# Expert layers on tokens sorted by their pair of experts, instead of every expert on every token

## What was changed

The tokens are held in two halves of 4096, and each layer is done in one phase per half: eight phases. Ahead of a phase the half's tokens are sorted by the pair of experts they chose: VectorE counts and ranks them, and GpSimd scatters the token rows to a place in DRAM with 32 indirect DMAs of 128 rows of 544 bytes. A phase then has eight blocks of 512 sorted tokens with two experts each, and five extra slots for blocks in which more than two experts are needed: 21 slots, 168 in all. Each slot's weights come from DRAM, where prepared weights were put (a prepared expert is 921 KB), by an expert number that is read into a register. Routing of the next phase is done in slots 4 to 8 of a phase. In `down`, two of the four slices keep the three fp32r products, and the other two become one fp32 matmul each. ScalarE makes one gelu per slice, and VectorE copies the high part of the two split slices. `finish` reads the expert output from DRAM.

The core of the diff:

```diff
+NPHASES = 2 * LAYERS
+GTILES = TILES // 2
+GBLOCKS = GTILES // CHUNK
+PAIRS = [(0, 1), (0, 2), (0, 3), (1, 3), (1, 2), (2, 3)]
+CLASSES = len(PAIRS)
+HOLDS = [(0, 1, 2), (0, 3, 4), (1, 4, 5), (2, 3, 5)]
+EXTRAS = CLASSES - 1
+GROUPS_OF = EXTRAS + GBLOCKS
+GSLOTS = EXTRAS + 2 * GBLOCKS
+NSLOTS = NPHASES * GSLOTS
+NBLOCKS = NPHASES * GROUPS_OF
+NPLAN = 2 * GBLOCKS + 2 * EXTRAS
...
+SPLIT = 2
+WPART = 2 * FF + 2 * SPLIT * C
+WTAIL = (FT - SPLIT) * C
+WOFF = 8
+WREST = WTAIL + WOFF
+WROW = WPART + WREST
+WB = 4
+PREPARE = [9, 12, 16, 19]
 WEIGHT_SCALE = 2.0 ** 14
...
+        m, r = divmod(s, GSLOTS)
+        j = r if r < EXTRAS else EXTRAS + (r - EXTRAS) // 2
+        return m * GROUPS_OF + j, 0 if r < EXTRAS else (r - EXTRAS) % 2
...
+            def store_weights(w):
+                sp.wait_ge(prepared, w + 1)
+                sp.dma_start(d_w[w, :, 0:WPART], parts[w % 2][:].bitcast(F32)).then_inc(w_out[w % 2], 16)
+                sp.dma_start(d_w[w, :, WPART:WPART + WTAIL],
+                             w2_raw[w % 2][:, SPLIT:FT, :].rearrange("p f c -> p (f c)")).then_inc(w_out[w % 2], 16)
+                sp.dma_start(d_w[w, :, WPART + WTAIL:WROW], offs[w % 2][:]).then_inc(w_out[w % 2], 16)
...
+            def load_slot(s):
+                n, k = block_of(s)
+                m = phase(n)
+                g, l = m % 2, m // 2
+                col = 2 * GBLOCKS + n % GROUPS_OF if real(n) < 0 else k * GBLOCKS + real(n)
+                if s % GSLOTS == 0:
+                    sp.wait_ge(plan_ready, m + 1)
+                    for p in range(2):
+                        sp.wait_ge(w_out[p], 48 * (l + 1) * EXPERTS // 2)
+                wait(sp, yT_ready, s - WB + 1)
+                w = planned(g, col, EXPERTS - 1)
+                src = d_w[ds(w + l * EXPERTS, 1)].rearrange("o p n -> p (o n)")
+                sp.dma_start(wr[s % WB][:].bitcast(F32), src[:, 0:WPART]).then_inc(w_in[s % WB], 16)
+                sp.dma_start(wf[s % WB][:], src[:, WPART:WROW]).then_inc(w_in[s % WB], 16)
+            def load_rows(n):
+                m = phase(n)
+                g, b = m % 2, real(n)
+                wait(sp, xh_ready, n - 2)
+                if b < 0:
+                    b = planned(g, 2 * GBLOCKS + EXTRAS + n % GROUPS_OF, GBLOCKS - 1)
+                src = d_rows[ds(b * CHUNK + g * GTILES, CHUNK)]
+                sp.dma_start(row[n % 3][:], src.rearrange("t p c -> p t c")).then_inc(row_in[n % 3], 16)
+            def load_stage(m):
+                g = m % 2
+                sp.wait_ge(scattered, 16 * GTILES * (m + 1))
+                sp.dma_start(stage[g][:], d_rows[g * GTILES:(g + 1) * GTILES].rearrange("t p c -> p t c"))\
+                    .then_inc(stage_in[g], 16)
...
+            for s in range(NSLOTS):
+                n, k = block_of(s)
+                m, r = divmod(s, GSLOTS)
+                if r == 0:
+                    sp.wait_ge(plan_ready, m + 1)
+                    load_stage(m)
+                    load_rows(n)
+                    load_rows(n + 1)
+                if k == 0 and phase(n + 2) == m:
+                    load_rows(n + 2)
+                load_slot(s)
...
+            def scatter(q):
+                g = q % 2
+                pool.wait_ge(idx_ready, q + 1)
+                for t in range(GTILES):
+                    nc.gpsimd.indirect_dma_start(d_rows.rearrange("t p c -> (t p) c"),
+                                                 bass.IndirectOffsetOnAxis(idx[g][:, t:t + 1], 0),
+                                                 stage[g][:, t, :], None).then_inc(scattered, 16)
...
+            def send_home(m):
+                g = m % 2
+                pool.wait_ge(home_ready, g + 1)
+                for b in range(GBLOCKS):
+                    pool.wait_ge(y_taken, m * GSLOTS + EXTRAS + 2 * b + 2)
+                    for t in range(b * CHUNK, (b + 1) * CHUNK):
+                        nc.gpsimd.indirect_dma_start(d_y.rearrange("t p c -> (t p) c"),
+                                                     bass.IndirectOffsetOnAxis(home[g][:, t:t + 1], 0),
+                                                     stage[g][:, t, 0:C], None).then_inc(y_out, 16)
...
-                    if f < HALF:
-                        kept = nc.scalar.activation(hs[0][:, e % 2, f, :], U[f], ACT.Gelu,
-                                                    bias=bias[:, e * FT + f:e * FT + f + 1])
-                    kept.then_inc(h_ready, 1)
-
...
+                    bias = wf[s % WB][:, WTAIL + f:WTAIL + f + 1]
+                    if f < SPLIT:
+                        nc.scalar.activation(h[:, f, :], U[f], ACT.Gelu, bias=bias).then_inc(h_ready, 1)
+                    else:
+                        nc.scalar.activation(hf[:, s % 2, f - SPLIT, :], U[f], ACT.Gelu, bias=bias).then_inc(h_ready, 1)
...
+            def norm(n):
+                m = phase(n)
+                g, b, c = m % 2, real(n), share[n % 6]
+                x = row[n % 3]
+                dve.wait_ge(row_in[n % 3], 16 * (n // 3 + 1))
                 wait(dve, xh_ps, n)
...
+                    for k in range(2):
+                        last = nc.vector.tensor_tensor(prod[:, k], x[:, :, COL_SHARE:COL_SHARE + EXPERTS],
+                                                       chosen[g][:, k, :, b].unsqueeze(1)
+                                                       .to_broadcast([P, CHUNK, EXPERTS]), ALU.mult)
+                    last.then_inc(prod_ready, 1)
+                    dve.wait_ge(prod_ready, n + 1)
+                    nc.vector.reduce_sum(c[:], prod[:], axis=AX.X).then_inc(share_ready, 1)
...
-                    if k == 1:
-                        nc.vector.tensor_copy(hs[0][:, e % 2, tiles], h[:, tiles]).then_inc(h_high, 1)
-                        dve.wait_ge(h_high, EXPERTS * n + e + 1)
-                    nc.vector.tensor_tensor(hs[1][:, e % 2, tiles], h[:, tiles], hs[0][:, e % 2, tiles],
-                                            ALU.subtract).then_inc(h_low[k], 1)
...
+            def low(s):
+                dve.wait_ge(h_ready, FT * s + SPLIT)
+                wait(dve, yT_ps, s - 1)
+                nc.vector.tensor_copy(hs[0][:, s % 2], h[:]).then_inc(h_high, 1)
+                dve.wait_ge(h_high, s + 1)
+                nc.vector.tensor_tensor(hs[1][:, s % 2], h[:], hs[0][:, s % 2], ALU.subtract).then_inc(h_low, 1)
...
+            def add(s):
+                n, k = block_of(s)
+                m = phase(n)
+                g, b, c = m % 2, real(n), share[n % 6]
+                if s % GSLOTS == 0:
+                    dve.wait_ge(stage_in[g], 16 * (m // 2 + 1))
+                dve.wait_ge(y_ps, s + 1)
+                dve.wait_ge(share_ready, n + 1)
+                wait(dve, y_taken, s)
+                wait(dve, extra_added, EXTRAS * m + min(s % GSLOTS, EXTRAS))
+                if b < 0:
+                    at = dve.value_load(plan[g][0:1, 2 * GBLOCKS + EXTRAS + n % GROUPS_OF:
+                                                2 * GBLOCKS + EXTRAS + n % GROUPS_OF + 1],
+                                        min_val=0, max_val=GBLOCKS - 1)
+                    nc.vector.tensor_tensor(z[:], Y.rearrange("p (t c) -> p t c", c=C), bcast(c[:, 0], C),
+                                            ALU.mult).then_inc(y_taken, 1)
+                    dve.wait_ge(y_taken, s + 1)
+                    home_of = stage[g][:, ds(at * CHUNK, CHUNK), 0:C]
+                    nc.vector.tensor_tensor(home_of, home_of, z[:], ALU.add).then_inc(extra_added, 1)
+                else:
+                    for t in range(CHUNK):
+                        acc = stage[g][:, b * CHUNK + t, 0:C]
+                        last = nc.vector.scalar_tensor_tensor(acc, Y[:, t * C:(t + 1) * C], c[:, k, t:t + 1], acc,
+                                                              ALU.mult, ALU.add)
+                    last.then_inc(y_taken, 1)
...
+            def route_offsets(q):
...
+            for s in range(NSLOTS + 4):
+                if s < NSLOTS:
+                    n, k = block_of(s)
+                    if k == 0 and n + 1 < NBLOCKS:
+                        turned_low(n + 1)
+                    if closes(s) and n + 2 < NBLOCKS:
+                        norm(n + 2)
+                if 0 <= s - 2 < NSLOTS:
+                    add(s - 2)
+                    f = ended(s, 2)
+                    if f is not None and routed(f):
+                        statistics(f)
+                if s < NSLOTS:
+                    low(s)
+                    if (w := prepare_at(s)) is not None:
+                        prepare(w)
...
-                    nc.tensor.matmul(YT, w2[0][:, e, f, :], high, start=(f == 0), stop=False)
-                    nc.tensor.matmul(YT, w2[0][:, e, f, :], low, start=False, stop=False)
-                    last = nc.tensor.matmul(YT, w2[1][:, e, f, :], high, start=False, stop=(f == FT - 1))
...
+            def down(s):
+                wait(pe, yT_ready, s)
+                pe.wait_ge(h_low, s + 1)
```

(242 more changed lines are left out.)

662 lines of the change are left out of this document (320 added, 342 removed).

## The program it belongs to

```python
def _moe_layer(x, rw, rb, g, b, w1, b1, w2, b2):
    logits = jnp.einsum('bsh,he->bse', x, rw) + rb
    probs = jax.nn.softmax(logits, axis=-1)
    vals, idx = jax.lax.top_k(probs, K)          # K = 2 of E = 4
    vals = vals / vals.sum(axis=-1, keepdims=True)
    mu = x.mean(axis=-1, keepdims=True)
    xc = x - mu
    xhat = xc * jax.lax.rsqrt((xc * xc).mean(axis=-1, keepdims=True) + EPS)
    xe = xhat[None] * g[:, None, None, :] + b[:, None, None, :]
    h = jax.nn.gelu(jnp.einsum('ebsh,ehf->ebsf', xe, w1) + b1[:, None, None, :], approximate=False)
    y = jnp.einsum('ebsf,efh->ebsh', h, w2) + b2[:, None, None, :]
    expert_out = x[None] + y
    comb = jnp.einsum('bsk,bske->bse', vals, jax.nn.one_hot(idx, E, dtype=x.dtype))
    return jnp.einsum('bse,ebsh->bsh', comb, expert_out)
```

## Baseline

| | before |
|---|---|
| time, median of 3 runs | 4617.27 us (4616.59 to 4617.51) |
| the profiled execution: time, span | 4618.3 us, 4616.5 us |
| TensorE busy, of the span | 4319.5 us (94%) |
| VectorE | 3325.4 us (72%) |
| ScalarE | 3201.3 us (69%) |
| GpSimd | 1820.3 us (39%) |
| DMA, mean over the span | 29 GB/s |

### Its profile

The page is one execution under the profiler, slowest core; times in us unless marked ns, Lnnn a source line. Parts: engine busy times, 40 slices in busy tenths (PEclk is TensorE's granted clock), DMA queues, the critical chain, the costliest instruction groups (busy, mean ns, idle before and its releaser), DMA issues. The chain is left out here.

```text
span 4616.5 us, 94772 instructions
## 1 busy us (share of the span) xinstructions
PE 4319.5 (94%) x28214; PEld 3308.5 (72%) x28214; DVE 3325.4 (72%) x7728; ACT 3201.3 (69%) x6955; POOL 1820.3 (39%) x2790
## 2 busy tenths in 40 slices
PE   3579999999999999999999969999999999999997
PEld 3457777777777777777777758887888788778877
DVE  6647777777777777777777757777777877787761
ACT  3457777777777777777777757676766677767752
POOL 1117776777767776777677730000000000000000
PEclk8679999999999999999999989999999999999999
DMA  4460000000000000000000000000000000000006
GB/s 120 121 189 24 20 23 21 24 18 24 21 22 23 20 23 21 24 19 23 22 22 23 20 26 0 0 0 19 0 0 0 19 0 0 0 1 0 0 30 190
DMA packets 205990, 132.93 MB, mean 29 GB/s; under 512 B 22257, under 2 KB 193121, under 8 KB 205921
## 3 DMA queue, kind: packets, MB, share of 16 engines
q1 hardware_dynamic: 196304, 129.79, 9.8%
q10 hardware_dynamic: 9616, 2.31, 0.3%
HBM read 80.41 MB, written 51.64 MB: 29 GB/s over the span
## 5 line engine op out<-in xcount | busy, mean ns | idle before, releaser
L1057 DVE TENSOR_REDUCE at_nmax<-psum 128x2 f32<-128x256 f32 (+1 forms) x1024 | 562.9, 550 | 514.4 <-PE psum L1321 514.4
L1319 PE MATMUL psum<-at_qk 128*128 128x256 f32 (+1 forms) x2048 | 913.0, 527 | 6.6 <-ACT at_prob L1169 0.3
L1178 ACT ACTIVATE at_high<-psum 128x256 f16<-128x256 f32 (+1 forms) x1024 | 513.1, 501 | 369.4 <-PE psum L1336 369.4
L1722 DVE TENSOR_TENSOR mo_h_low<-mo_h,mo_h_high 128x1024 fp32r<-128x1024 f32 x512 | 628.4, 1227 | 191.9 <-ACT mo_h_high L1632 181.9
L1169 ACT ACTIVATE at_prob<-psum,at_nmax 128x128 f32<-128x128 f32 (+1 forms) x2048 | 752.2, 427 | 1.7 <-DVE at_nmax L1057 1.6
L1630 ACT ACTIVATE mo_h<-psum,mo_bias 128x512 f32<-128x512 f32 x1024 | 682.4, 700 | 82.9 <-PE psum L1897 50.6
L1604 POOL TENSOR_TENSOR mo_fresh_mv<-mo_fresh_var,mo_minus_half 128x4 f32<-128x4 f32 x63 | 63.6, 1009 | 1558.1 <-DVE mo_fresh_var L1771 1558.0
L1065 DVE SCALAR_TENSOR_TENSOR at_low<-psum,at_high 128x256 f16<-128x256 f32 (+1 forms) x1024 | 567.5, 554 | 90.9 <-ACT at_high L1178 43.8
L1336 PEld LDWEIGHTS psum<-eye,at_prob 128*128 128x128 f32 x3072 | 367.6, 141 | 229.6 <-issue 126.9
L1336 PE MATMUL psum<-eye,at_prob 128*128 128x128 f32 x3072 | 502.8, 273 | 0.0
L1639 ACT ACTIVATE mo_yT<-psum,mo_b 128x512 f32<-128x512 f32 x256 | 176.8, 690 | 403.7 <-PE psum L1906 400.2
(11 more groups left out here) (241 smaller groups left out, 10131.8 us busy)
## 6 DMA issues: line engine op xcount, KB each, us to landing
d_o<-at_o SPq DMA_DIRECT2D x128, 128.0 KB, 1.9
fi_o<-d_o SPq DMA_DIRECT2D x16, 1024.0 KB, 5.9
d_vs<-se_vals SPq DMA_DIRECT2D x8, 1056.0 KB, 6.1
at_vsel<-d_vs SPq DMA_DIRECT2D x128, 66.0 KB, 1.8
at_qk<-d_kvT SPq DMA_DIRECT2D x64, 128.0 KB, 2.1
d_ks<-se_keysT SPq DMA_DIRECT2D x8, 768.0 KB, 6.4
at_ksel<-d_ks SPq DMA_DIRECT2D x128, 48.0 KB, 1.7
tk_x<-x SPq DMA_DIRECT2D x8, 512.0 KB, 5.4
```

What stands on the lines that cost most here:

```text
L1057: nc.vector.tensor_reduce(nmax[:, u, :], S[u % 2][:, 0:2 * unit_keys(u)].rearrange("p (a k) -> p a k", a=2), AX.X, ALU.max, negate=True).t ...
L1178: nc.scalar.activation(high[:, u % 2, 0:n], PT[u % 2][:, 0:n], ACT.Copy, scale=WEIGHT_SCALE).then_inc(high_ready, 1)
L1319: nc.tensor.matmul(out, qk[:, h, t * P:(t + 1) * P], qk[:, base:base + h + 2:h + 1, 0:n], start=True, stop=False)
L1722: nc.vector.tensor_tensor(hs[1][:, e % 2, tiles], h[:, tiles], hs[0][:, e % 2, tiles], ALU.subtract).then_inc(h_low[k], 1)
```

## Expected

The prediction took TensorE to bound the expert layers: 4,617 us less 560 for fewer passes plus 300 for waits, opening and finish is 4,357, said as 4,340 because some reads hide; range 4,220 to 4,470 us.

## Measured

The kernel now needs 6.3% less time.

| | before | after |
|---|---|---|
| time, median | 4617.39 us (4616.59 to 4618.82) | 4323.88 us (4321.91 to 4327.46) |
| ratio to before | | 0.9365, 95% interval 0.9349 to 0.9381 |
| span of the profiled execution | 4616.5 us | 4325.3 us |
| first `up` matmul | 2729.8 us | 2788.6 us |
| first load of finish | 4481.0 us | 4179.8 us |

The forecast was 4,340 us, with a range of 4,220 to 4,470. By the spans, 360.0 us fall away between the first `up` and finish, the opening takes 58.8 us more and finish 10.0 us more: 291.2 in all.

A forecast was written before the change was run, and what follows sets the result against it.

The forecast's parts named there:

- slots instead of passes: Expert layers: 168 slots of 7.4 us, 1,243 us, replace 256 passes of 7.05 us, 1,805 us: 560 us less.
- phase starts: Each phase's start: 2.2 MB of sorted rows read ahead of norm's rows, 11 us, about 84 over seven starts.
- the two engines wait on each other: Every slot: VectorE comes near TensorE's 7.4 us, both in order, so waits cost 0.5 us per slot, 84 us.
- opening: Before the first matmul: routing, preparing weights through DRAM and scattering cost some 100 us, a guess.
- finish and the last rows: Kernel's end: finish reads 4.2 MB more, 22 us, and the last rows go home in 10.
- The first step: Expert layers: TensorE bounds them, 492 of 500 us busy in their middle.
- the third term: Every slot: VectorE and TensorE, so close in work, wait on each other 0.5 us, 84 us in all.
- the way to a slower kernel: Scatters: each indirect DMA holds GpSimd 5 us, phases take 235 instead of 167 us, about 4,850 us; slower 0.07.

## Review

### Why the prediction was right, and where its terms were off

The main cause is the number of passes. Sorting the tokens by their pair of experts leaves 168 slots instead of 256 passes of one expert over 512 tokens, and a slot costs TensorE about what a pass did: 32 empty slots added to the changed kernel cost 212.9 us, 6.65 each, against 6.84 for a pass before. At 6.84 us, 88 passes fewer are 602 us. Of these the kernel keeps 293.5 by the medians (4617.39 to 4323.88). The slots that are left are dearer than passes by 0.44 us (7.28 in the run in which the three waits named below were removed together), 74 us in all, and the rest went to waits and to the opening, the time before the first matmul of the layers. By the spans, and counted from 2,680 us, where the forecast let the layers begin:

| term, us | forecast | measured | by |
|---|---|---|---|
| slots instead of passes | -560 | -577 | 168 slots of 7.28, 1223.7 us, instead of 1801.0 from 2,680 us to the first load of finish before |
| phase starts | +84 | +84 | run with the rows asked for ahead of the 2.2 MB read |
| the two engines wait on each other | +84 | +87 | 55 with the weight preparation moved, 32 with the routing spread |
| opening | +100 | +109 | from 2,680 us to the first `up` at 2788.6; the kernel before took 50 for this, which the forecast had among its passes |
| finish and the last rows | +32 | +10 | finish 145.5 instead of 135.5 us; the last rows are within the slots |
| sum | -260 | -287 | -291 between the spans |

The four us between the last two sums are those by which the three moves gave less together (167.5 us) from first `up` to finish than the sum of what they gave alone (171).

The first step, that TensorE bounds the layers and goes on bounding them, was right: with the three waits gone it is 99% busy at full clock between phase starts, and VectorE waits for it. A slot was forecast at 7.4 us and is 7.28 without those waits. Of this, 18 fp32r matmuls at 0.23 us are 4.14 and the two fp32 matmuls 1.72 by the spacing of starts, which leaves 1.42 for transposes, router and gaps, where 1.4 was forecast. That the fp32 pair was forecast at 1.8 is in part luck: the forecast took a group of attention's matmuls for 124 of 256 columns and doubled their price, but that group is 62 records of 512 columns and 62 of 256, two records for each matmul, and the two misreadings nearly cancel.

The phase starts were right in cause, and the size came out: the rows that VectorE's norm of a phase's first blocks wants stand in SyncE's queue behind the 2.2 MB read, which took 11.4 us from issue to landing where 11 were forecast. At one such start VectorE waited 17.5 us for the rows and TensorE 11.6, and asking for the rows first took 84 us off. TensorE's waits there are 72 us over seven starts; what lies beyond them fits the slower matmuls behind each wait (below).

The step that failed, though the total stood, is the third term, where the size came out by luck. The forecast was that VectorE, so close to TensorE in work per slot, costs every slot 0.5 us. It doesn't: plain slots follow each other at 7.1 us with VectorE waiting, and with 0.68 us of VectorE's work per slot handed back to ScalarE the time fell by 21 us only, not by most of the 84. What there is are waits at fixed places, made by the order of the work. In three of eight phases two router matmuls stood behind offsets of the next layer's weights, which VectorE reads late in the same slot (34.7 us of waits; moving the preparation by one slot gave 55 us). And routing in five slots in a row put VectorE behind, so that TensorE waited for the next block's low part and for the counts of pairs (23.3 and 13.3 us of waits). Spreading the routing gave 32 us; it took the first of these waits away, while the second only moved to the instruction behind (14 us there).

These gains are more than the waits. With the three moves together (rows first, preparation moved, routing spread), 128 of TensorE's 144 us of waits went, and the kernel took 172 us less. The clock is the other part: after such a wait the granted clock was 0.51 to 0.74 for some us, and at the lower level matmuls of 512 columns started 0.43 us apart, not 0.23. Over the layers the mean granted clock was 0.94 in the kernel after and 0.99 with the moves, and the same matmuls were busy 1230.4 and 1185.4 us: 45 us. That term was missing in the forecast.

The opening was called a guess, because no row priced a scatter, and came close. The 32 indirect DMAs were issued in some 40 of its 109 us, with the weights prepared beside them. That also closes the way to a slower kernel, which needed 5 us for each: they took 1.26, and a later phase's scatter, issued from 3032 to 3074 us, was done with that long before the next phase's first rows were asked for, at 3116. The term that was put too high is the last: finish reads 4.2 MB more and took 10 us longer, not 22.

### What to carry to other kernels

When work is cut by dropping whole passes, price the pass on the engine that bounds it, and then look for the places where the new order makes that engine wait: first loads behind a large one in the same queue, a read that shares a slot with the matmul that needs its buffer, a run of small operations in consecutive slots. An average closeness of two engines says little; name the instruction that waits. And where a change has several parts, undo each alone: here the sorting gave the gain, and the copy in place of the second gelu cost 21 us. The third part was not undone: the two fp32 matmuls in `down` take 1.72 us where the six fp32r matmuls whose place they take would be 1.38 at 0.23 each, so they may cost TensorE some 57 us over 168 slots, by estimate. Nor are spare slots free: five of 21 in each phase are there for mixed blocks, and 40 at 6.65 us are 266 us, also an estimate.

### What the runs showed of the hardware that was not expected

An indirect DMA that scatters 128 rows of 544 bytes held GpSimd's queue for 1.26 us from one to the next, of which 0.96 count as busy (start, us, instruction, of the kernel after):

```profile
2768.21 0.95 POOL L1757 DMA_INDIRECT d_rows<-stage,mo_idx  x1 [0.30 <-issue]
2769.47 0.95 POOL L1757 DMA_INDIRECT d_rows<-stage,mo_idx  x1 [0.30 <-issue]
```

That is the issue, not the transfer: those that send the output home are 0.96 us on GpSimd and 3.0 us to landing (medians). The page "Perfetto Trace Analysis" of the Trainium skill, section "DMA Instruction — SWDGE (GPSIMD)", says that the end the profiler shows for such a DMA is that of descriptor generation, and the two numbers agree with it.

A wait was paid for a second time behind it: in the routing slots of one phase TensorE waited 4.6 us, and the granted clock, 1.00 up to 3045 us, was 0.58 in the next 5 us and 0.74 in the 5 after. And the core moved 319 GB/s in the 10 us around a phase start (3115 to 3125 us), where the forecast reckoned with 192; the profile gives a DMA share of 1.14 for that window, so the figure is rough.
